# Lightning attention and SwiGLU block on eight cores: unstacked scores, shorter scale chains, four FFN buffers, new orders, and GpSimd for the activations' low parts

## What was changed

The stacks and their DMAs go: scores read k and q in place, three terms of 32 rows for each head, each head of a group in its own row group of the array. `q_parts` and `k_parts` move to the place where the stacks were. The reciprocal square roots take one Newton step and one step of higher order instead of three Newton steps; powers of two are got with shifts on the exponent, one scale for each matrix piece group instead of one for each block. The sum of squares of the down weights is scaled behind the sum, by GpSimd, instead of in front of it. `silu_g` and `h32` get four buffers each. The low part of the FFN's inner activations, the gates of the last chunk and the last addition of three of the five output tiles go to GpSimd. The order of many ScalarE, VectorE and TensorE steps is redrawn; ScalarE takes the looks at down1 and down2.

```diff
-GT_AT, WO_AT, RES_AT, X2_AT = 2, 3, 3, 6
-GT_SPLIT_AT = 1
-FFN_NORMS = {0: "gu2", 11: "down"}
-FFN_SQUARES = {0: ("down0",), 3: ("down2",), 8: ("down1",)}
-FFN_HIGHS = {2: ("gate2",), 3: ("up2",), 13: ("down0",), 15: ("down1",), 17: ("down2",)}
-DOWN_POWERS_AT = 11
+GT_AT, WO_AT, RES_AT, X2_AT = 1, 3, 3, 6
+GT_SPLIT_AT = 0
+FFN_NORMS = {0: "gu2", 12: "down"}
+FFN_SQUARES = {0: ("down0",), 4: ("down2",), 8: ("down1",)}
+FFN_HIGHS = {5: ("gate2",), 7: ("up2",), 13: ("down0",), 15: ("down1",), 17: ("down2",)}
+DOWN_POWERS_AT = 12
-LOOK_AT, LOOK_READ_AT = {13: 2, 20: 3}, {3: 1, 14: 2, 19: 3}
-FFN_LOWS = {1: ("up1",), 7: ("gate2",), 9: ("up2",), 15: ("down0",)}
-ACT_LOOKS = ("gate0", "up0", "gate1", "up1")
-ACT_LOOKS_AT = {0: "gate1", 3: "up1"}
+LOOK_AT, LOOK_READ_AT = {12: 2, 19: 3}, {2: 1, 12: 2, 17: 3}
+FFN_LOWS = {7: ("gate2",), 9: ("up2",), 15: ("down0",), 18: ("down1",)}
+ACT_LOOKS = ("gate0", "up0", "gate1", "up1", "down1", "down2")
+ACT_LOOKS_AT = {0: "gate1", 1: "up1", 20: "down1"}
+POOL_TILES = 3
+H_RING, HIGH_LAG, DOWN_SUMS_AT = 4, 1, 8
...
-            sp.wait_ge(pe["stp"], 1)
-            stack(k_parts, k_stack, (0, 1, 0), k_stacked, k_lo)
-            stack(q_parts, q_stack, (0, 0, 1), q_stacked, q_lo)
             load("gate1")
             load("up1")
...
             def scores(c):
...
-                for h in range(H):
-                    g, j = divmod(h, HPG)
-                    last = nc.tensor.matmul(score[j][:, g * C:(g + 1) * C], k_stack[0:3 * DH, h, tile(c)],
-                                            q_stack[0:3 * DH, h, tile(c)], start=True, stop=True, skip_group_check=True)
+                for g in range(HG):
+                    for s, w in TERMS:
+                        for j in range(HPG):
+                            rows = slice(j * DH, (j + 1) * DH)
+                            last = nc.tensor.matmul(score[j][:, g * C:(g + 1) * C], k_parts[s][rows, g, tile(c)], q_parts[w][rows, g, tile(c)],
+                                                    start=(g == 0 and (s, w) == TERMS[0]), stop=(s, w) == TERMS[-1], skip_group_check=True,
+                                                    tile_position=(j * DH, 0))
...
             def rsqrt(y, t, vv):
                 yield from linked(ts(y.bitcast(I32), vv.bitcast(I32), -0.5, RSQRT_SEED, ALU.mult, ALU.add))
-                for _ in range(3):
-                    yield from linked(tt(t, y, y, ALU.mult))
-                    yield from linked(stt(t, t, -0.5, vv, ALU.mult, ALU.mult))
-                    yield from linked(stt(y, t, 1.5, y, ALU.add, ALU.mult))
+                yield from linked(tt(t, y, y, ALU.mult))
+                yield from linked(stt(t, t, -0.5 / HALLEY, vv, ALU.mult, ALU.mult))
+                yield from linked(stt(y, t, 1.5, y, ALU.add, ALU.mult))
+                yield from linked(tt(t, y, y, ALU.mult))
+                yield from linked(tt(t, t, vv, ALU.mult))
+                yield from linked(stt(t, t, -1.25 / HALLEY, t, ALU.add, ALU.mult))
+                yield from linked(stt(y, t, 1.875, y, ALU.add, ALU.mult))
...
             for k, (half, c) in enumerate(STEPS):
...
                 dve.wait_ge(silu_done, k + 1)
-                if k >= 2:
-                    dve.wait_ge(h_lo, k - 1)
-                stt(h32[:, k % 2, :], bank_of["gu", k][:, HALF:2 * HALF], sc_up[:, c:c + 1], silu_g[:, k % 2, :],
+                if k >= H_RING:
+                    dve.wait_ge(h_lo, k - H_RING + 1)
+                stt(h32[:, k % H_RING, :], bank_of["gu", k][:, HALF:2 * HALF], sc_up[:, c:c + 1], silu_g[:, k % H_RING, :],
                     ALU.mult, ALU.mult).then_inc(freed["gu"], 1)
...
-                if k >= 1:
-                    hidden_low(k - 1)
...
-            low("down1")
-            look("down1")
+
             low("down2")
             read_look(4)
-            look("down2")
             read_look(5)
...
+            def hidden_low(k):                        # GpSimd
+                half, c = STEPS[k]
+                tok = slice(half * HALF, (half + 1) * HALF)
+                pool.wait_ge(h_hi, k + 1)
+                sub(h_t[1][:, c, tok], h32[:, k % H_RING, :], h_t[0][:, c, tok]).then_inc(h_lo, 1)
+
+            for k in range(DOWN_SUMS_AT):
+                hidden_low(k)
...
+            for k in range(DOWN_SUMS_AT, 2 * FC):
+                hidden_low(k)
+            for n, (t, a, b) in enumerate(OUT_TILES[:POOL_TILES]):
+                pool.wait_ge(freed["dn"], n + 1)
+                nc.gpsimd.tensor_tensor(x2[:, t, a:b], x2[:, t, a:b], u_sb[:, t, a:b], ALU.add).then_inc(pool_final, 1)
```

More of the change, by code:

```diff
@@ L12 @@
+import math
 from contextlib import ExitStack
@@ L54 @@
 MAGNITUDE = 0x7FFFFFFF
-HALF_EXPONENT = float(0x20400000)
-RSQRT_SEED = float(0x5F3759DF)
+HALF_EXPONENT, ROOT_UP, INVERSE_UP = 0x7F800000, float(65 << 23), float((254 - 65 + 15) << 23)
+HALLEY = math.sqrt(3 / 8)
+RSQRT_SEED = float(0x5F08D9DF)
+GATE = (3 / 256) ** (1 / 7)
+GATE_SEED = float(0x5EFCD9DF)
 C_IDENT, C_BLOCK, N_CONST = 0, P, 2 * P
@@ L95, in n_norms @@
 def n_norms(g):
-    name, pieces = GROUPS[g]
-    return sum(PIECES[PIECE_NO[p]][3] if per_block(name) else 1 for p in pieces)
+    return len(GROUPS[g][1])
 RAW_RING = 3
@@ L216, in build_program @@
         o_sb, u_sb = sb("o_sb", [2, D]), sb("u_sb", [NT, D])
-        silu_g, h32 = (kd_region[:, i, :].rearrange("p (n t) -> p n t", n=2) for i in range(2))
+        silu_g = kd_region[:].rearrange("p n t -> p (n t)").rearrange("p (n t) -> p n t", n=H_RING)
+        h32 = sb("h32", [H_RING, HALF])
         d_row = state0[:].rearrange("p g e -> p (g e)")
@@ L275, in build_program @@
         k_decay_ready, q_dec_done, inter_done, state_decayed, state_ready = sem("k_decay_ready"), sem("q_dec_done"), sem("inter_done"), sem("state_decayed"), sem("state_ready")
-        o_copied, r_ready, g_done = sem("o_copied"), sem("r_ready"), sem("g_done")
-        silu_done, h_hi, h_lo, final = sem("silu_done"), sem("h_hi"), sem("h_lo"), sem("final")
-        STACK_DMAS = 3 * HPG * 16
+        o_squared, r_ready, g_done = sem("o_squared"), sem("r_ready"), sem("g_done")
+        square_junk = ctx.enter_context(nc.sbuf_tensor("square_junk", [P, D], BF16))
+        silu_done, h_hi, h_lo = sem("silu_done"), sem("h_hi"), sem("h_lo")
+        final, pool_final = sem("final"), sem("pool_final")
         def tile(t):
@@ L306, in weights_ready, with high_done @@
             eng.wait_ge(*low_done(piece))
+        def high_done(piece):
+            n, k2 = PIECE_NO[piece], PIECE_NO["k2"]
+            return (k2_high, 1) if n == k2 else (w_hi, n + 1 if n < k2 else n)
         def low_done(piece):
@@ L327, in rows @@
                 return x[t0 * C:(t0 + n) * C, :].rearrange("(t p) f -> p t f", p=P)
[L329 to L335, removed]
             sp.dma_start(xa[:, 0:2, :], rows(x_pre, 0, 2)).then_inc(xp_loaded[0], 16)
@@ L376, in _ @@
             for n, (t, a, b) in enumerate(OUT_TILES):
-                sp.wait_ge(final, n + 1)
+                sp.wait_ge(*((pool_final, n + 1) if n < POOL_TILES else (final, n + 1 - POOL_TILES)))
                 sp.dma_start(out[t * C:(t + 1) * C, a:b], x2[:, t, a:b]).then_inc(stored, 16)
@@ L406, in norms @@
                 ps = claim("nm")
-                nc.tensor.matmul(ps[:, 0:n], ones[:], ss[:, g, 0:n], start=True, stop=True).then_inc(pe["nm"], 1)
+                wide = 2 if name.startswith("gu") else 1
+                for col in range(0, n, wide):
+                    last = nc.tensor.matmul(ps[:, 0:wide], ones[:], ss[:, g, col:col + wide], start=(col == 0), stop=(col + wide == n))
+                last.then_inc(pe["nm"], 1)
             def transposes(kind, src):
@@ L586, in either_way @@
                 before = turn[0], dict(last_of), dict(uses)
-                with te.If(some == 0):
-                    exact()
+                first, second = (exact, general) if i < len(LOOKS) - 1 else (general, exact)
+                with te.If(some == 0 if first is exact else some != 0):
+                    first()
                 turn[0] = before[0]
@@ L650, in _ @@
             token_major("vo", xto, 2, "v")
+            scores(0)
             weights_ready(te, "u")
@@ L762, in square @@
                     wait_raw(act, n)
+                    col = GROUPS[g][1].index(p)
+                    total = down_ss[:, col:col + 1] if m == "down" else ss[:, g, col:col + 1]
+                    last = nc.scalar.activation(flat[p][1].bitcast(BF16), raw_of(n), ACT.Square, accum_out=total)
                     if m == "down":
[L765 to L774, removed]
+                        last.then_inc(down_squares, 1)
+                if m != "down" and p == GROUPS[g][1][-1]:
                     last.then_inc(squares, 1)
@@ L868, in _ @@
             x_high("xp", xtp, 0, x_hi, X_UP, bank_of["xp", 0])
-            for piece in ("k0", "k1", "k2"):
+            for piece in ("k0", "k1"):
                 high(piece)
@@ L975, in _ @@
             act.wait_ge(inter_done, NT)
```

(90 more changed lines are left out.)

127 lines of the change are left out of this document (52 added, 75 removed).

## What the kernel has to compute

```python
# x: (4, 1024, 512) f32, 16 heads of 32, blocks of 64 in the reference
x = x + attn(layernorm(x))
x = x + ffn(layernorm(x))

def attn(x):                                   # linear attention with decay
    q, k, v, u = split(x @ W_qkvu.T, 4)
    q, k = silu(heads(q)), silu(heads(k)); v = heads(v)
    for each block:                            # s = slope_rate of the head
        inter = (q * exp(-s*i)) @ kv
        intra = ((q @ k.T) * exp(-s*(i-j)) for i >= j) @ v
        kv    = exp(-s*BLOCK) * kv + (k * exp(-s*(BLOCK-i))).T @ v
        o     = inter + intra
    o = o * rsqrt(mean(o*o) + 1e-6)
    return (u * o) @ W_out.T

def ffn(x):                                    # inner size 1408, ternary weights
    g = (x @ gate_w.T) * gate_s
    h = silu(g) * ((x @ up_w.T) * up_s)
    return (h @ down_w.T) * down_s
```

## The kernel as it stood

| what | value |
|---|---|
| median of 3 runs (lowest, highest) | 198.62 us (198.59, 199.31) |
| the profiled execution's own time | 199.06 us |
| span of the slowest core in it | 197.2 us |
| spans of the 8 cores | 193.6 to 197.2 us |
| mean granted clock of TensorE, slowest core | 0.973 |
| PE busy | 176.3 us (89%) |
| DVE busy | 155.0 us (79%) |
| ACT busy | 133.7 us (68%) |
| POOL busy | 49.6 us (25%) |

### One profiled run, no edit

The page is one execution under the profiler, slowest core; times in us unless marked ns, Lnnn a source line. Parts: engine busy times, 40 slices in busy tenths (PEclk is TensorE's granted clock), DMA queues, the critical chain, the costliest instruction groups (busy, mean ns, idle before and its releaser), DMA issues.

```text
span 197.2 us, 3725 instructions; the slowest of 8 cores (193.6 to 197.2 us)
## 1 busy us (share of the span) xinstructions
PE 176.3 (89%) x1352; PEld 117.7 (60%) x1352; DVE 155.0 (79%) x360; ACT 133.7 (68%) x261; POOL 49.6 (25%) x65
## 2 busy tenths in 40 slices
PE   7959898999999997998889999969999799888970
PEld 7953444755444554775775557627989689353640
DVE  2589789978993988988988989998689686992090
ACT  4699798897999466699968668995584696500000
POOL 2024040899002515763588500000000000000000
PEclk9999999999999999999978999987999999999996
DMA  4999805004156777993011056205000000000032
GB/s 103 289 263 378 251 3 213 3 0 150 66 213 148 171 168 159 282 333 130 12 44 55 0 191 239 105 3 216 2 0 3 0 3 3 0 3 0 3 125 94
DMA packets 8582, 21.83 MB, mean 111 GB/s; under 512 B 1008, under 2 KB 4336, under 8 KB 7408
## 3 DMA queue, kind: packets, MB, share of 16 engines
q1 hardware_dynamic: 8416, 21.50, 35.0%
q10 hardware_dynamic: 144, 0.02, 0.1%
HBM read 17.32 MB, written 1.05 MB: 93 GB/s over the span
## 4 chain that ended last, share of the span: by engine, by line
DVE 32%; ACT 23%; PE 20%; DMA 8%; issue 8%; SPq 4%; POOL 2%; ACTq 0%; DVEq 0%; POOLq 0%
DVE kvq_up L1110 5%; DMA raw<-w_k 4%; DMA raw<-w_gate 4%; SPq L334 4%; PE main L434 4%; PE main L564 3%; DVE kd_region L1360 3%; DVE stacks L1107 3%; PE sc_ps L720 3%; ACT gate_region L771 3%; ACT kvq_up L771 2%; PE main L720 2%; ACT att_h L754 2%; ACT stacks L754 2%; PE sc_ps L564 2%
## 5 line engine op out<-in xcount | busy, mean ns | idle before, releaser
L471 PE MATMUL main<-xto_region,kvq_up 128*128 128x512 f16 x84 | 18.4, 379 | 0.0
L564 PE MATMUL main<-pre_v,gate_region 128*128 128x256 f16 x88 | 14.1, 285 | 1.8 <-issue 1.8
L754 ACT ACTIVATE att_h<-kd_region 128x256 f16<-128x256 f32 x22 | 9.0, 410 | 7.4 <-DVE kd_region L1360 7.0
L471 PEld LDWEIGHTS main<-xto_region,kvq_up 128*128 128x128 f16 x84 | 8.2, 100 | 9.4
L564 PE MATMUL main<-pre_v,kvq_up 128*128 128x256 f16 x88 | 13.9, 282 | 0.0
L1411 POOL TENSOR_TENSOR tmp<-kd_region,tmp 128x512 f16<-128x512 f32 x7 | 9.5, 1357 | 15.4 <-DVE xb L1063 8.1
L1110 DVE SCALAR_TENSOR_TENSOR kvq_up<-raw,w_scale,kvq_up 128x2048 f16<-128x2048 f32 (+2 forms) x7 | 12.0, 1728 | 1.7 <-ACT kvq_up L754 1.7
L564 PE MATMUL sc_ps<-pre_v,kvq_up 128*128 128x256 f16 x88 | 13.2, 273 | 0.0
L564 PE MATMUL sc_ps<-pre_v,gate_region 128*128 128x256 f16 x88 | 13.2, 272 | 0.0
L771 ACT ACTIVATE kvq_up<-raw 128x512 bf16<-128x512 f32 (+2 forms) x14 | 11.2, 798 | 1.6 <-DMA raw<-w_k 1.6
L720 PE MATMUL main<-stacks,att_h 128*128 128x512 f16 x44 | 10.0, 379 | 1.8 <-DVE att_h L1352 0.9
(11 more groups left out here) (228 smaller groups left out, 448.6 us busy)
## 6 DMA issues: line engine op xcount, KB each, us to landing
raw<-w_gate SPq DMA_DIRECT2D x2, 1024.0 KB, 6.6
raw<-w_up SPq DMA_DIRECT2D x2, 1024.0 KB, 8.3
stacks<-tmp SPq DMA_DIRECT2D x12, 128.0 KB, 2.3
stacks<-gate_region SPq DMA_DIRECT2D x12, 128.0 KB, 2.3
xa<-x_pre SPq DMA_DIRECT2D x2, 512.0 KB, 7.5
raw<-w_v SPq DMA_DIRECT2D x2, 512.0 KB, 10.7
xb<-x_own SPq DMA_DIRECT2D x1, 1024.0 KB, 14.0
raw<-w_q SPq DMA_DIRECT2D x1, 1024.0 KB, 16.1
```

What stands on the lines that cost most here:

```text
L471: last = nc.tensor.matmul(ps[:], weight(m, s, c)[:, g * P:(g + 1) * P], a[w][:, c, :], start=(c == 0 and n == 0), stop=(c == DC - 1 and n ...
L564: last = nc.tensor.matmul(ps[:, i * HALF:(i + 1) * HALF], weight(m, w, c)[:, cc * P:(cc + 1) * P], x2t[part][:, cc, tok], start=(part == 0 ...
L754: copy = lambda dst, src, **k: nc.scalar.activation(dst, src, ACT.Copy, **k)
```

## Timing with the edit

Change in run time: -4.2%.

| kernel | median us (lowest to highest) | ratio to before (95% interval) |
|---|---|---|
| before, beside it | 198.62 (198.59 to 199.31) | |
| changed | 190.52 (189.28 to 190.73) | 0.9584 (0.9548 to 0.9619) |

A forecast was written before the change was run, and what follows sets the result against it. TensorE was taken as nearest its limit, so the change could only fill its gaps and shorten both ends. Terms gave 198.6 - 6.3 + 1.5 = 193.8, stated as 194.2 us because some gaps only move; range 190.5 to 198.7.

The forecast's parts named there:

- What bounds the kernel: Whole kernel: TensorE is nearest its limit, busy 176.3 of 197.2 us, the rest of its time lost in short waits.
- 0.8 us at the start from shorter chains: Start of the kernel, a normalisation and scale chain: losing several links of about 0.2 us saves 0.8 us.
- 2 us of the 3.4 us between 76 and 100 us: Attention part: gate1 comes earlier and the vectors are less crowded, saving 2 us of TensorE's 3.4 us idle.
- 1 us at 110 to 160 us: Stretch from 110 to 160 us: a saving of 1 us, with no wait named for it.
- 2.2 us behind the last FFN step: Behind the last FFN step: down1 earlier and looks on ScalarE save 2.2 us while TensorE runs dry.
- 0.3 us from the final additions shared with GpSimd: End of the kernel: sharing the final additions with GpSimd saves 0.3 us.
- 1.5 us added by narrow score matmuls: Attention scores: 192 matmuls of 32 rows replace 64 of 96; with overlapping row tiles, about 1.5 us added in all.
- 7 us at worst: Attention scores: if row tiles do not overlap, a chunk costs 2.6 us, adding 7 us in all.
- GpSimd takes 0.6 to 0.75 us for a subtraction and keeps up: FFN steps: GpSimd's 128x256 subtraction takes 0.6 to 0.75 us, under the 1.75 us a step takes TensorE.
- the slower end: Scores and FFN: narrow matmuls run one after another and GpSimd slows VectorE, about 201 us; chance of slower 0.12.

## Afterwards

### Why the prediction was right in direction and short by half

The kernel went from 198.62 to 190.52 us, ratio 0.958. The forecast was 194.2 us with a range down to 190.5, so the result lies inside the range by a hair: the direction was well founded, but that the range held is luck, as terms missed on both sides. The main cause: TensorE, the busiest engine, lost most of its short waits. On a core at full clock its work from the first projection to the last matmul took 166.3 us instead of 175.4. It was busy for 161.1 of these instead of 162.4 us, and idle for 5.2 instead of 13.0 us. Two parts are shown to carry more than half. With the long reciprocal-root and scale chains put back the kernel took 193.91 us (ratio 0.974, about 3.1 us, of which 2.3 us on cores at full clock). With the FFN's order of before it took 194.31 us (ratio 0.978, about 4 us, of which 2.3 us on cores at full clock).

- **What bounds the kernel** (TensorE, by its waits rather than by its work): right. TensorE's busy time fell by 2.7 us, the span by 8.3 us.
- **0.8 us at the start from shorter chains**: the mechanism was right, the term for chains too small. Putting the long chains back cost 0.8 us between the first projection and the first chunk's output and 1.3 us between the first gate transposes and the first FFN step, where x2 is normalised. The time up to the first projection shows no gain: it was 13.2 to 14.7 us over the cores before and 13.4 to 15.7 us after.
- **2 us of the 3.4 us between 76 and 100 us, because gate1 is loaded earlier and the vectors are less crowded**: the size was below what came (the idle time there fell to 0.3 us), and the first reason failed. With only the stacks taken out the kernel took 199.14 us, ratio 1.0025: the wait ahead of the scores (1.3 us) went, and the wait for the PSUM bank behind ScalarE's square grew from 0.7 to 1.5 us. With that bank given back early too, the wait moved once more, to 1.5 us at the second gate transposes (198.66 us, ratio 1.0015). In the changed kernel, with the order of TensorE's and ScalarE's queues redrawn, these waits are absent or at most 0.2 us. That the order does it is argued from the traces and was not tried.
- **1 us at 110 to 160 us**: the most mis-sized term. No wait was named for it, while on a core at full clock there were 1.6 us at the look at up1, 1.2 us ahead of step 16, where a branch begins, and 0.9 us at the sums of gate2 and up2. The first seven FFN steps took 2.9 and 2.5 us less on the two cores that had full clock before. The steps behind them gained nothing (28.7 us in both kernels on the one, 0.5 us more on the other): the wait ahead of step 16 went, and one of 0.70 and 1.27 us for a part of x2 that ScalarE writes came ahead of step 8.
- **2.2 us behind the last FFN step**: near (1.9 us from the last group of FFN matmuls to the last matmul, 23.1 to 21.3 us), with a misread row under it. The low part of 2.66 us and the look of 1.23 us were down1's and not down2's: down2 has three blocks, and that row has four. Three waits of 0.88, 0.96 and 0.76 us went, and one of 1.17 us came, for the read of down1's look, which now stands behind down2's low part. The source of the row, and down2's own, in the kernel before:

```profile
L1107 DVE SCALAR_TENSOR_TENSOR stacks<-wo_region,sc_dn,stacks x4: 745/746/747, 171.6 to 173.6; 128x512 f16<-128x512 f32 x4
L1107 DVE SCALAR_TENSOR_TENSOR stacks<-raw,sc_dn,stacks x3: 741/743/745, 175.5 to 176.8; 128x512 f16<-128x512 f32 x3
```

- **0.3 us from the final additions shared with GpSimd**: did not come. VectorE's last addition ended 1.8 us behind TensorE's last matmul in both kernels. Beside GpSimd's additions one of VectorE's took 1.20 us where its like took 0.42 us.
- **1.5 us added by narrow score matmuls, 7 us at worst**: wrong in sign. 48 of 32 rows took 0.78 us, 16 ns each, where the 16 of 96 rows took 0.89 us (from their start to that of the next matmul). The step that failed was to take 25 ns, the quickest small matmul of before, as the bound: those used all 128 rows. (By the forecast's own prices, 1.2 us instead of 0.9 for each of four chunks, the term would also have been 1.2 us and not 1.5.) The Trainium skill ("TensorE: Matmul & The Clock Gate", Part 3 on packing small matmuls) says that tiles in different row groups run at the same time, and the trace agrees: a 128-column pass alone is 55 ns.
- **GpSimd takes 0.6 to 0.75 us for a subtraction and keeps up**: right (720 ns) but beside the point. Its side cost was named only under the slower end: with the subtractions back on VectorE the kernel took 189.18 us, ratio 0.951 against 0.958. VectorE's scaled subtractions with two big inputs in SBUF took up to 1169 ns beside GpSimd and 746 ns without; the FFN product, with one input in PSUM, took 480 ns in both. The Trainium skill ("SBUF — State Buffer", "Who interferes with whom") says that a VectorE instruction with two SBUF inputs contends with a GpSimd one that reads SBUF, and that one with at most one, outside its two-port modes, does not; both numbers agree.

Open: how the 8.1 us divide exactly. The parts undone one by one (by the ratios 3.1, 4.0 and minus 1.5; at full clock 2.3, 2.3, minus 0.8, and 1.3 for the buffers) need not add up, since a wait that goes uncovers the next. Some 3 to 4 of the 8.2 to 9.1 us at full clock are in none of them. Which of the redrawn orders in the attention part turned the stacks' removal into time was not tried.

### What to carry to other kernels

Where one engine is busy nine tenths and the rest is short waits, size a change by the sum of all its waits in each stage, and ask for every one that goes which wait ends next: taking out the 24 stack copies gave nothing alone. Chains of tiny operations deserve a term wherever the bounding engine stands behind them. And follow a row to its tile before building on it: the number of its instructions can already say which piece it is. Before work goes to an idle GpSimd, look at which VectorE instructions with two SBUF inputs run beside it and whether the bounding engine waits for them.

### What the runs showed of the hardware

- Matmuls of 32 rows in four row groups ran at 16 ns each for 128 columns (48 in 0.78 us); one 128-column pass over the full array took 55 ns.
- VectorE's scaled subtraction of 128x512 with two inputs in SBUF took 1.17 us beside a GpSimd subtraction and 0.74 us without; GpSimd's 128x256 subtraction took up to 1.09 us beside it and 0.67 us without. VectorE's final addition of 128x256 took 1.20 us beside GpSimd's and 0.42 us without.
- TensorE's granted clock fell on single cores behind short waits. In the run with the FFN's old order it fell on core 7 behind a wait of 1.74 us that ended at 144.2 us: the mean is 0.83 from 140 to 150 us, part of it at 1.2 and the rest at 2.4 GHz. Three of eight cores fell, five with the same wait did not; the FFN steps behind the first seven took 31.8 us on the three and 30.2 us on the five. In the kernel before six of eight cores fell behind the wait of 1.6 to 1.8 us that ended between 128 and 132 us and that all eight had. The cores of the changed kernel were at 1.00 from 20 to 180 us.
- The metric is the slowest core, so such a fall counts even on one core, and so does a late start. With the stacks out alone, three cores with a mean clock of 1.000 had spans of 192.5 to 193.4 us, but the slowest one had 197.8 us: its clock fell twice, and it began its first projection 2.5 to 3.5 us later.
